# Squares and straight rotary products taken bank by bank in two local-attention layers

### Which function is being tuned?

```python
qkv = h @ wqkv                       # h: tokens x 128, wqkv: 128 x 1536
q, k, v = jnp.split(qkv, 3, axis=-1)
q = l2norm(q) * qs                   # t / clip(norm of each head's 64 features, 1e-12)
k = l2norm(k) * ksc
q = q * cos * scale + rotate_half(q) * sin * scale
k = k * cos / scale + rotate_half(k) * sin / scale
o = local_attention(q, k, v)         # windows of 64 queries, 128 keys
x = x + o @ wo
```

### What does the change do?

The squares and the straight product are each split in two instructions, one for each bank. ScalarE takes the q squares at the head of a round, ahead of the copy of the transposed q, and the k squares behind that copy, where it took both before. VectorE takes the straight q product once the q squares are taken, and the straight k product once the k squares are. The squares alternate between two buffers (one is new, 4 KB a partition), so a square waits for the sums of two tiles back. The exchanged products stay as they are: two instructions, each over both banks. The semaphores of squares and straight products now count two a tile, and all who wait on them count alike.

```diff
+        "sq": sb("squared", [P, 2, BLK]),
...
-    sq = early[:, 0:2, 0:BLK]
+    sq = (early[:, 0:2, 0:BLK], w["sq"][:, :, :])
...
                     if t >= 1:
-                        pe.wait_ge(s_sq, t)
+                        pe.wait_ge(s_sq, 2 * t)
                         pe.wait_ge(s_turned, 2 * t)
-                        pe.wait_ge(s_plain, t)
+                        pe.wait_ge(s_plain, 2 * t)
...
-            def square(t):
-                act.wait_ge(s_qk, 2 * t + 2)
-                if t >= 1:
-                    act.wait_ge(s_ss, t)
-                act.activation(sq, ps[:, QK:QK + 2, :], ACT.Square).then_inc(s_sq, 1)
+            def square(t, i):
+                act.wait_ge(s_qk, 2 * t + i + 1)
+                if t >= 2:
+                    act.wait_ge(s_ss, t - 1)
+                act.activation(sq[t % 2][:, i, :], ps[:, QK + i, :], ACT.Square).then_inc(s_sq, 1)
...
             for i in range(ROUNDS):
+                if i < T:
+                    square(i, 0)
                 if 0 <= i - LAG_T < T:
                     copy_q(i - LAG_T)
                 if i < T:
-                    square(i)
+                    square(i, 1)
...
-            def plain_part(t):
-                dve.wait_ge(s_sq, t + 1)
+            def plain_part(t, i):
+                dve.wait_ge(s_sq, 2 * t + i + 1)
...
-                got = ps[:, QK:QK + 2, :].rearrange("p i (h d) -> p i h d", d=LD)
-                dve.tensor_tensor(heads(rot[t % 2]), got,
-                                  straight[:, t].unsqueeze(2).to_broadcast([P, 2, LH, LD]), ALU.mult).then_inc(s_plain, 1)
+                got = ps[:, QK + i, :].rearrange("p (h d) -> p h d", d=LD)
+                dve.tensor_tensor(heads(rot[t % 2])[:, i, :, :], got,
+                                  straight[:, t, i].unsqueeze(1).to_broadcast([P, LH, LD]), ALU.mult).then_inc(s_plain, 1)
...
                 if i < T:
-                    plain_part(i)
-                if i < T:
+                    plain_part(i, 0)
+                    plain_part(i, 1)
                     exchange(i)
```

More of the change, by code:

```diff
@@ L1041, in _ @@
                 if i == T and not last:
-                    sp.wait_ge(s_plain, T)
+                    sp.wait_ge(s_plain, 2 * T)
                     sp.wait_ge(s_turned, 2 * T)
@@ L1158, in turn_out @@
                 now = min(t + LAG_O + 1, T)
-                pe.wait_ge(s_sq, now)
+                pe.wait_ge(s_sq, 2 * now)
                 pe.wait_ge(s_turned, 2 * now)
-                pe.wait_ge(s_plain, now)
+                pe.wait_ge(s_plain, 2 * now)
                 if t >= 1:
@@ L1403, in rotate @@
                 pool.wait_ge(s_turned, 2 * t + 2)
-                pool.wait_ge(s_plain, t + 1)
+                pool.wait_ge(s_plain, 2 * t + 2)
                 pool.tensor_tensor(rot[t % 2], turned[t % 2], rot[t % 2], ALU.add).then_inc(s_sum, 1)
@@ L1488, in plain_part @@
                     dve.wait_ge(s_t, 2 * (t - 1))
-                got = ps[:, QK:QK + 2, :].rearrange("p i (h d) -> p i h d", d=LD)
-                dve.tensor_tensor(heads(rot[t % 2]), got,
-                                  straight[:, t].unsqueeze(2).to_broadcast([P, 2, LH, LD]), ALU.mult).then_inc(s_plain, 1)
+                got = ps[:, QK + i, :].rearrange("p (h d) -> p h d", d=LD)
+                dve.tensor_tensor(heads(rot[t % 2])[:, i, :, :], got,
+                                  straight[:, t, i].unsqueeze(1).to_broadcast([P, LH, LD]), ALU.mult).then_inc(s_plain, 1)
             def sums(t):
-                dve.wait_ge(s_sq, t + 1)
+                dve.wait_ge(s_sq, 2 * t + 2)
                 if t >= 2:
                     dve.wait_ge(s_inv, t - 1)
-                dve.tensor_reduce(norm[:, t % 2, 0, :].rearrange("p (i h) -> p i h", i=2), heads(sq), X_AXIS,
+                dve.tensor_reduce(norm[:, t % 2, 0, :].rearrange("p (i h) -> p i h", i=2), heads(sq[t % 2]), X_AXIS,
                                   ALU.add).then_inc(s_ss, 1)
```

### Where does the old version spend its time?

One profiled execution on the slowest core, in us unless ns is written; L12 is line 12 of the kernel. 1 busy time (PEld: TensorE's weight loads), 2 busy tenths in 40 slices (PEclk: granted clock), 3 DMA queues, 4 the chain that ended last, 5 costly groups with the idle time before them and its releaser, 6 DMA issues. The chain is left out here.

```text
span 897.2 us, 20021 instructions
## 1 busy us (share of the span) xinstructions
PE 804.6 (90%) x7712; PEld 429.1 (48%) x7712; DVE 654.1 (73%) x1278; ACT 584.7 (65%) x1285; POOL 328.1 (37%) x287
## 2 busy tenths in 40 slices
PE   5768899999999999999998689999998699999987
PEld 2324333333333333334337356666754256766755
DVE  5768889899989999998405667777642477777543
ACT  4663375778668888888893377766642286767631
POOL 4420000000000000000004899998333798898340
PEclk9985889899969999999999999999999799999999
DMA  5000000000000000000007011111400011211101
GB/s 190 1 1 2 2 1 2 1 2 3 1 1 3 1 2 2 1 2 2 3 1 259 12 37 35 43 34 39 128 8 1 12 37 34 46 33 44 31 19 36
DMA packets 26530, 24.95 MB, mean 28 GB/s; under 512 B 12442, under 2 KB 19908, under 8 KB 26180
## 3 DMA queue, kind: packets, MB, share of 16 engines
q1 hardware_dynamic: 26436, 23.67, 9.7%
HBM read 12.13 MB, written 1.05 MB: 15 GB/s over the span
## 5 line engine op out<-in xcount | busy, mean ns | idle before, releaser
L678 DVE TENSOR_REDUCE max_part<-ps 128x1 f32<-128x512 f32 (+3 forms) x640 | 342.9, 602 | 24.7 <-PE ps L555 12.1
L634 ACT ACTIVATE probs<-ps 128x512 f32<-128x512 f32 (+3 forms) x640 | 289.5, 550 | 64.5 <-PE ps L571 36.0
L555 PE MATMUL ps<-k_stack,q_stack 48*128 48x512 bf16 (+3 forms) x640 | 165.7, 374 | 6.0 <-DVE max_part L678 2.0
L571 PE MATMUL ps<-q_stack,k_stack 50*128 50x512 bf16 (+3 forms) x640 | 165.1, 366 | 6.6 <-DMA q_stack<-max_rows 5.0
L586 PE MATMUL ps<-probs,v_rows 128*32 128x512 f32 (+3 forms) x1280 | 154.1, 554 | 2.6 <-ACT early L640 1.6
L661 POOL CAST max_high<-max_neg 128x16 bf16<-128x16 f32 x16 | 3.1, 197 | 366.6 <-DVE max_neg L685 366.6
L1413 POOL TENSOR_TENSOR norms_l<-norms_l,minus_half 128x16 f32<-128x16 f32 x32 | 93.7, 2929 | 2.7
L555 PEld LDWEIGHTS ps<-k_stack,q_stack 48*128 48x128 bf16 x640 | 48.9, 98 | 91.0 <-DVE max_part L678 44.0
L571 PEld LDWEIGHTS ps<-q_stack,k_stack 50*128 50x128 bf16 x640 | 47.7, 95 | 89.6 <-DVE max_part L678 38.2
L1490 DVE TENSOR_TENSOR early<-ps,xpos_tab 128x1024 f32<-128x1024 f32 x32 | 39.2, 1225 | 69.1 <-ACT early L1292 69.1
L1082 PE MATMUL ps<-wqkv,h_t 128*128 128x512 f32 x128 | 71.6, 649 | 13.6 <-DVE early L1477 9.8
(11 more groups left out here) (118 smaller groups left out, 1315.5 us busy)
## 6 DMA issues: line engine op xcount, KB each, us to landing
v_shifted<-v_l SPq DMA_DIRECT2D x62, 130.0 KB, 2.3
early<-in_rope SPq DMA_DIRECT2D x4, 512.0 KB, 8.4
xpos_tab<-in_xpos SPq DMA_DIRECT2D x2, 1024.0 KB, 6.5
wqkv<-in_wqkv SPq DMA_DIRECT2D x2, 768.0 KB, 7.5
xpos_tab<-in_xpos SPq DMA_DIRECT2D x2, 768.0 KB, 9.6
x_rows<-in_x SPq DMA_DIRECT2D x4, 256.0 KB, 3.6
q_stack<-max_rows SPq DMA_DIRECT2D x64, 2.0 KB
early<-xa SPq DMA_DIRECT2D x32, 32.0 KB
```

The source lines that it names most:

```text
L555: mm = pe.matmul(dst, qs[own(par), pair, t // TPB, t % TPB * P:(t % TPB + 1) * P], ks[own(par), pair, c, 0:keys], start=True, stop=not diag)
L571: mm = pe.matmul(dst, ks[own_with_max(par), pair, kt // TPB, kt % TPB * P:(kt % TPB + 1) * P], qs[own_with_max(par), pair, q, off:BLK], st ...
L634: act.activation(probs[:, s % DEPTH, j // 2, par, 0:BLK - off], ps[:, plan.slot_bank[plan.score_slot[s][j]], 0:BLK - off], ACT.Exp, scale= ...
L678: dve.tensor_reduce(mpart[:, t % 2, 2 * par + pair % 2, c:c + 1], ps[:, plan.unit_bank[n], 0:width(n)], X_AXIS, ALU.max).then_inc(s_smr, 1)
```

### What were the times without the change?

| | us |
|---|---|
| median of 3 runs | 900.3 |
| lowest and highest | 897.89, 900.78 |
| the profiled execution, its own time | 899.02 |
| its span in the profile | 897.2 |
| TensorE matmuls busy in the span | 804.6 (90%) |
| VectorE busy | 654.1 (73%) |
| ScalarE busy | 584.7 (65%) |
| GpSimd busy | 328.1 (37%) |

### Did it help?

Change in run time: -0.65%.

The changed kernel took 893.73 us in the median of 6 runs (892.98 to 896.27), against 899.72 us for the kernel before on the same chip (6 runs, 896.71 to 902.49): a ratio of 0.9935, 95% interval 0.9915 to 0.9954, so 4.1 to 7.6 us faster. The profiled execution took 893.65 us, its span 891.8 us.

A forecast was written before the change was run, and what follows sets the result against it. It took TensorE as nearly the limit, held up in two places by the ScalarE and VectorE chain emptying the query and key banks. Gains of 7 + 4 - 1 = 10 us gave 890.3 us, between 885 and 896.5.

The forecast's parts named there:

- The full rounds, 7.0 us forecast: TensorE's waits before the output transposes: only the wait itself can be won, about 0.35 us in each of 20 rounds.
- held rounds: Rounds where TensorE, idle 0.19 us, waits before the output transposes until VectorE's exchanged products have emptied the banks; 20 counted.
- the banks come free 1.0 us sooner: After the k projection, half square, half product and exchanged pair remain: 2.5 us against 3.5 until TensorE may write again.
- The starts of the layers, 4 us forecast: Nothing else fills TensorE there, so 1.0 us returns in each of 4 q projection waits on the exchanged products.
- The copy of q behind the q square, 1 us taken off: ScalarE's copy of turned q may come 0.1 to 0.2 us later, holding k transposes in some rounds; 1 us deducted.
- the rival: The q square delays q's copy and the k transposes: 16 us lost against 11 won, 905 us; chance of slower 0.04.

### Why was the prediction right in direction and range, and too high in its gain?

The main cause of what was measured: with squares and straight product taken bank by bank, the two query and key banks come free sooner, and at the start of each layer, where nothing else fills TensorE, it waits less for them. The two starts became 1.5 and 2.0 us shorter in the two pairs of traces, and TensorE's idle time in them fell from 24.5 and 23.9 us to 22.5. In the steady rounds the change gives next to nothing (0.9 us in all), because the product's other condition was met only 0.18 us ahead of the one removed. Another 1.7 us lies in TensorE's clock in the stretch from the last scores to the end; why it differs there is not shown. The remaining 1.3 to 1.8 us of the 5.9 were not located in a pair of traces; they go with runs of the kernel before at a lower granted clock.

The forecast was 890.3 us, 885 to 896.5; measured were 893.73 us, and 895.35 in a second series (5.9 us below the kernel before in both). That the time came inside the range is in part luck: the parts that the forecast had gave 2.4 to 2.9 us together, which would have been about 897 us, outside it. The rest came from stretches and runs where the clock differed, which it did not have.

**The full rounds, 7.0 us forecast: this step failed.** It said that 20 held rounds give 0.35 us each, once the banks come free 1.0 us sooner. The twelve-round stretches of the two layers gave 0.43 and 0.44 us, 0.87 in all, about 0.04 a round. The row of VectorE's idle time named one releaser, the square, and the forecast took it for the only one. But the straight product also waits until the transposes of q and k of two tiles back have read the buffer that it writes. In the round that was read those ended at 594.20 us, the square at 594.38. With the square out of the way, VectorE's wait of 1.38 us became one of 1.30 us for the transposes, and the product in halves took 0.06 us longer to reach the exchanged pair. With, in addition, the q half's wait changed to the q transposes alone, a full round took 8.30 us instead of 8.64 and the kernel 889.44 us; the two twelve-round stretches were then 6.4 us shorter than before the change. So 0.35 us for a held round was a right price for a thing that the change alone didn't bring.

**The starts of the layers, 4 us forecast.** The forecast had four waits of a q projection for the exchanged products and 1.0 us off each. All four lie in the second layer, and two of them fell by 1.0 us (3.77 to 2.81, 2.98 to 1.95), one by 0.4 (1.02 to 0.58) and one not at all (1.04); the one such wait of the first layer's start fell from 0.95 to 0.58. The stretches around the starts shortened by only 1.5 us in one pair of traces and 2.0 in the other: the forecast added up single waits and did not follow who came next. In the first layer's start TensorE's waits for GpSimd grew from 2.0 to 3.9 us (to 3.1 in the second trace), since GpSimd has a fixed 7.6 us of work a tile there (a 2.36 us sum, 0.25 clip, 2.93 power, 1.90 product and the gaps). In the changed kernel with GpSimd's clip left out, about 0.34 us a tile, those waits fell to 0.7 us and the two starts became 2.4 us shorter than with the change, 1.8 of it in the first layer.

GpSimd took 2.36 us to add two 128x1024 operands, VectorE 1.22 us to multiply two of that size, one of them in PSUM. By the Trainium skill (GPSIMD Engine Reference, section 4.1, Engine selection), elementwise work on two inputs is about twice as slow on GpSimd; by that rule, these rows agree, 1.9 times.

**The copy of q behind the q square, 1 us taken off.** TensorE's waits for that copy rose from 1.9 to 3.2 us between 540 and 860 us (2.3 to 3.0 in the second pair of traces). The size was right, and the rival, a delay of the k transposes by over 0.5 us in each of 32 rounds, was not: in a full round the k transposes stand at the same place as before, 2.60 us behind the q projection.

**What the forecast did not have: TensorE's clock.** The stretch from the second layer's last scores to the end, where no changed instruction runs, was 1.7 and 1.8 us shorter in the two pairs of traces. All eight traces on record (two of each kernel, one of each of four variants) have the same 2.1 us wait of TensorE in it. Here TensorE's hidden projections in the kernel before:

```profile
870.89 3.01 PE L1196 MATMUL ps<-early,w 128*128 128x512 f32 x4 [2.12 <-DVE early L1552]
```

And of the changed kernel:

```profile
867.17 1.95 PE L1197 MATMUL ps<-early,w 128*128 128x512 f32 x4 [2.12 <-DVE early L1555]
```

The granted clock around that wait, from the windows view (columns: stretch, its length, busy us and instructions of PE, PEld, DVE, ACT and POOL, then granted clock, DMA share, GB/s), in the kernel before:

```profile
867.00:874.00 7.00, 4.88 (x11) 1.83 (x10) 2.01 (x3) 2.86 (x7) 6.76 (x6) 0.83 0.13 39
874.00:881.00 7.00, 7.00 (x36) 4.64 (x35) 2.77 (x4) 1.31 (x2) 2.91 (x3) 0.92 0.12 37
```

And in the changed one:

```profile
863.00:870.00 7.00, 4.88 (x19) 2.36 (x18) 2.12 (x4) 3.48 (x7) 6.77 (x6) 1.00 0.13 39
870.00:877.00 7.00, 6.87 (x32) 3.93 (x31) 3.36 (x5) 1.37 (x2) 3.22 (x3) 1.00 0.14 40
```

After the same wait the clock fell to its lower level, 1.2 GHz, for some microseconds in the kernel before, and stayed at 2.4 GHz with the change. The stretch took 53.25 to 53.36 us in the three traces whose full rounds took squares and product whole (both of the kernel before, and one with the split in the first three tiles of a layer only), and 51.57 to 51.67 in the five that took them in halves. That goes with the change in all eight, but what ties it to the rounds ahead was not isolated and stays open. Full rounds, starts and end make 0.9 + 1.5 to 2.0 + 1.7 = 4.1 to 4.6 us. The rest of the 5.9 us goes with runs of the kernel before with a granted clock of 0.945 or less: 29 of 55, against none of 18 with the change. Without these 29 its median is 898.2 us, 3.3 us above the 894.9 of the 18. That the change itself keeps the clock up was not isolated. One such run was traced. Compared with the other trace of the same kernel, 1.1 and 2.6 us of it lie in the starts of the two layers, where waits of 3 to 4 us stand between short bursts of TensorE.

Here are TensorE's q and k projections at the start of layer 2, in the kernel before:

```profile
693.31 2.98 PE L1082 MATMUL ps<-wqkv,h_t 128*128 128x512 f32 x4 [1.30 <-ACT h_t L1286]
700.06 3.75 PE L1082 MATMUL ps<-wqkv,h_t 128*128 128x512 f32 x4 [3.77 <-DVE early L1477]
...
707.58 1.82 PE L1082 MATMUL ps<-wqkv,h_t 128*128 128x512 f32 x2 [2.98 <-DVE early L1477]
```

And in the changed kernel:

```profile
690.80 1.98 PE L1083 MATMUL ps<-wqkv,h_t 128*128 128x512 f32 x4 [1.30 <-ACT h_t L1287]
695.59 3.13 PE L1083 MATMUL ps<-wqkv,h_t 128*128 128x512 f32 x4 [2.81 <-DVE early L1480]
...
701.53 1.10 PE L1083 MATMUL ps<-wqkv,h_t 128*128 128x512 f32 x2 [1.95 <-DVE early L1480]
```

The second and third waits are about 1 us shorter. Behind a wait of 3.77 us four matmuls took 3.75 us in both traces of the kernel before; behind one of 2.8 us they took 3.13 and 3.43 us in the two of the changed kernel, so a shorter wait seems to cost less clock too. But chance moves the same matmuls as much: the first four, behind a wait of 1.30 us that the change does not touch, took 2.98 and 3.39 us before and 1.98 and 3.64 us with the change. By the Trainium skill (TensorE: Matmul & The Clock Gate, Part 1), the gate that follows TensorE's activity gives the clock two levels and nothing between, and how many matmuls run at the lower one can differ from run to run. The traces agree: every entry of the granted clock in the eight traces is 1.00 or 0.50, and these four matmuls took 1.98 us in one trace of the changed kernel and 3.64 us in the other.

### What carries over to other kernels?

A row of waits names the releaser that came last and hides the next one. Before pricing the removal of a wait, list every semaphore that the waiting instruction asks for and look up in the timeline when each was met: the gain in a steady round is at most the distance to the second, here 0.18 us out of a wait of 1.38, and 0.04 us came of it. When an instruction is split, split all its waits with it: the buffer wait of the q half was left at the old count, and giving it its own count brought more (5.6 us in the steady rounds) than the split had (0.9 us). Where a pipeline fills, add up the work per tile of every engine first, since the slowest of them can take over as soon as another gets faster, as GpSimd did here with 7.6 us a tile.

### What did the runs show of the hardware that was not expected?

The granted clock spread identical work by more than the change was worth in its rounds: 24 runs of one kernel ranged from 896.5 to 904.2 us, 13 with a granted clock of 0.950 to 0.952 (896.5 to 900.6 us) and 11 with 0.941 to 0.945 (901.4 to 904.2 us), while the full rounds (8.68 us) repeated within 0.01 us in two traces.

With squares and product whole from the fourth tile on, two buffers for the squares and increments of 2 instead of 1 on their semaphores, the full round took 8.79 us, 0.11 more than in the kernel before, with the same instructions at nearly the same lengths (square 1.02 us, product 1.23, exchanged pair 1.28). TensorE's wait before the output transposes was 0.30 us instead of 0.19. The traces show where the time goes. In the kernel before, the square and the product each raise their semaphore by 1 and carry one of their own waits; in this one they raise it by 2, none of the 26 squares and 26 products over both banks carries a wait, and all waits stand in a semaphore instruction ahead of them. In the steady rounds the squares then began 0.09 us behind the modelled end of the k projection instead of 0.04, and the products 0.09 us behind the square's end instead of 0.03; these two delays add up to the 0.11 us. Over all eight traces, none of the 144 instructions that raise a semaphore by more than 1 carries a wait. The increment was not varied alone, so the two buffers are not excluded as a part of the delay.
